# Causal attention units from the first query block to the last, with operands loaded by DMA per block and the mask added in two halves

### What is the reference?

```python
def proj(W, bias):
    return (jnp.einsum('bsd,ed->bse', x, W) + bias).reshape(b, s, H, DK).transpose(0, 2, 1, 3)
q, k, v = (proj(Wq, bq), proj(Wk, bk), proj(Wv, bv))
scores = jnp.einsum('bhqd,bhkd->bhqk', q, k) / np.sqrt(DK)
causal = jnp.tril(jnp.ones((s, s), dtype=bool))
scores = jnp.where(causal[None, None], scores, -1000000000.0)
attn = jax.nn.softmax(scores, axis=-1)
out = jnp.einsum('bhqk,bhkd->bhqd', attn, v)
```

### Which lines change?

The units run from the first query block to the last, the quads inside a block as before. The selecting matmuls and the copies out of PSUM are gone from the projection stage; the operands of all 16 heads are loaded from the stored parts by 12 DMAs per block of 512 tokens: those of block 0 are issued by SyncE and those of block 1 by ScalarE within the projection stage, those of blocks 2 and 3 by GpSimd after the fourth and the sixth unit's maxima. Twelve matmuls whose results nobody reads open the projection stage on TensorE. The mask of a diagonal tile is added by four matmuls with 64 rows and 256 columns instead of two with 128 rows and 512 columns; the two halves of the partitions serve the two heads. The steps behind a finished block (division, layer norm, router logits) run in the new order of blocks, and the turning of the last block's sums is put where the model finds room.

```diff
+def load_ops(eng, S, A, b):
+
+    eng.wait_ge(S.parts_out[b % 2], 32 * (b // 2 + 1))
+    for a in range(2):
+        at, heads = HEAD_B * a, slice(a, H, 2)
+        for count, row in ((3, 0), (2, 24), (1, 40)):
+            rows = slice(at + row, at + row + DK * count)
+            src = A["qk_parts"][1, 0:count, :, heads, blk(b)].rearrange("s d h t -> (s d) h t")
+            eng.dma_start(S.kop[rows, :, blk(b)], src).then_inc(S.ops_in[b], 16)
+            src = A["qk_parts"][0, 3 - count, :, heads, blk(b)].unsqueeze(0).to_broadcast([count, DK, NPAIR, TB])
+            eng.dma_start(S.qop[rows, :, blk(b)], src).then_inc(S.ops_in[b], 16)
 ...
+                if b == 0:
+                    sp.wait_ge(S.k_ones, NQ)
+                    load_ops(sp, S, A, 0)
 ...
-            def place(b):
-                for j in range(2):
-                    pe.wait_ge(part3, 2 * b + j + 1)
-                    for p in range(2):
-                        n = 4 * b + 2 * j + p
-                        if n >= 2:
-                            pe.wait_ge(placed, n - 1)
-                        for s in range(3):
-                            last = pe.matmul(pick_ps[n % 2][0:HEAD_B + KP, :], pick[:, j, p, s, :], parts[:, b % 2, j, s, :],
-                                             start=(s == 0), stop=(s == 2))
-                        last.then_inc(picked, 1)
 ...
-            turn(0)
-            turn(1)
-            project(0)
-            turn(2)
-            project(1)
-            turn(3)
-            place(0)
-            project(2)
-            place(1)
-            project(3)
-            place(2)
-            place(3)
+            pe.wait_ge(S.causal_in, 32)
+            pe.wait_ge(S.y_in[0], 32)
+            for _ in range(12):
+                pe.matmul(busy_ps[:, :], S.causal_t[:, 1, 0, :], S.causal_t[:, 1, :, :].rearrange("p r k -> p (r k)"), start=True, stop=True)
+            for b in range(NB):
+                turn(b)
+                project(b)
 ...
-            shift(0)
-            shift(1)
-            first_parts(0)
-            shift(2)
-            first_parts(1)
-            shift(3)
-            place(0)
-            for b in range(2, NB):
+            for b in range(NB):
+                shift(b)
                 first_parts(b)
-                place(b - 1)
-            place(NB - 1)
+            act.wait_ge(S.k_ones, NQ)
+            load_ops(act, S, A, 1)
 ...
-UNITS = [(i, g) for g in reversed(range(NB)) for i in range(NQ)]
+UNITS = [(i, g) for g in range(NB) for i in range(NQ)]
 ...
-    seen, mask, tail, move, round_trip = 0.06, 0.55, 0.17, 0.1, 6.0
+    seen, mask, tail, move, round_trip = 0.06, 0.3, 0.17, 0.1, 6.0
 ...
+            k = NU - NQ + len(unit_turns)
+            if n > NCH and k < NU - 1 and copied[k] is not None and pe > copied[k] + 0.3 and m not in late:
+                unit_turns[m] = k
 ...
+            def mask(banks, which):
+
+                for c in range(2):
+                    for a in range(2):
+                        h = half_rows(a)
+                        last = pe.matmul(banks[a].rearrange("p (r k) -> p r k", r=4)[:, :, blk(c, 64)], which[h, c, :], same[h, :, h],
+                                         start=False, stop=(c == 1))
+                        if c == 1:
+                            yield last
 ...
-                    for a in range(2):
-                        last = pe.matmul(bank[:, a, :], later[:, 0, :], same.rearrange("p r k -> p (r k)"), start=False, stop=True)
+                    for last in mask([bank[:, a, :] for a in range(2)], later_key):
+                        pass
 ...
-                        pe.matmul(banks[a][:, :], same[:, 0, :], later.rearrange("p r q -> p (r q)"),
-                                  start=False, stop=True).then_inc(st_ready, 1)
+                    for last in mask([banks[a][:, :] for a in range(2)], later_query):
+                        last.then_inc(st_ready, 1)
 ...
+                if u in (NQ - 1, NQ + 1):
+                    load_ops(pool, S, A, 2 + u // NQ)
```

More of the change, by code:

```diff
@@ L253, in _ @@
             sp.dma_start(S.bvB[:, :], A["bv"].to_broadcast([128, D])).then_inc(S.qkv_in, 16)
-            sp.dma_start(S.pick[:, :, :, :, :], A["pick"]).then_inc(S.qkv_in, 16)
-            sp.dma_start(S.one_col[:, :], A["one_col"]).then_inc(S.qkv_in, 16)
             sp.dma_start(S.causal_t[:, :, :, :], A["causal_t"]).then_inc(S.causal_in, 16)
@@ L968, in scatter @@
                                         None).then_inc(y_out[t % 3], 16)
-            pool.wait_ge(S.qkv_in, 64)
+            pool.wait_ge(S.qkv_in, 32)
             pool.tensor_tensor(S.wqkv[:, 2, :], S.wqkv[:, 2, :], S.gate_rows[:, 3, :], ALU.mult).then_inc(S.v_gated, 1)
@@ L1001, in stage_qkv @@
         ps = lambda n: ctx.enter_context(nc.psum_tensor(n, [128, TB], F32))
-        wqkv, bvB, pick, one_col = S.wqkv, S.bvB, S.pick, S.one_col
+        wqkv, bvB = S.wqkv, S.bvB
         rest = sb("qk_rest", [128, 2, 2, TB])
@@ L1007, in stage_qkv @@
         v_ps = [ps("v0"), ps("v1")]
-        pick_ps = [ps("pick0"), ps("pick1")]
+        busy_ps = ps("busy")
         sem = S.sem
@@ L1012, in stage_qkv @@
             sem("qk_mm"), sem("part1"), sem("rest_done"), sem("part2"), sem("part3"))
-        picked, placed = sem("picked"), sem("placed")
         v_mm, v_done = sem("v_mm"), sem("v_done")
@@ L1081, in _ @@
             load_y(act, 1)
-            act.wait_ge(S.k_ones, NQ)
             def shift(b):
@@ L1087, in shift @@
                                scale=S.mod[:, 6 + CA:7 + CA]).then_inc(S.h_ready, 1)
[L1089 to L1099, removed]
             def first_parts(b):
@@ L1106, in first_parts @@
                         act.wait_ge(S.parts_out[b % 2], 32 * (b // 2))
-                        act.wait_ge(picked, 4 * (b - 1))
                     act.activation(parts[:, b % 2, j, 0, :], qk_ps[j][:, :], ACT.Identity,
                                    bias=S.cols[:, BQ + j:BQ + j + 1]).then_inc(part1, 1)
-            shift(0)
-            shift(1)
-            first_parts(0)
-            shift(2)
-            first_parts(1)
-            shift(3)
-            place(0)
-            for b in range(2, NB):
+            for b in range(NB):
+                shift(b)
                 first_parts(b)
-                place(b - 1)
-            place(NB - 1)
+            act.wait_ge(S.k_ones, NQ)
+            load_ops(act, S, A, 1)
         @block.vector
@@ L1171, in later_parts @@
                         pool.wait_ge(S.parts_out[b % 2], 32 * (b // 2))
-                        pool.wait_ge(picked, 4 * (b - 1))
                     pool.tensor_copy(parts[:, b % 2, j, 1, :], rest[:, b % 2, j, :]).then_inc(part2, 1)
@@ L1217, with sums_at @@
 TURN_AT = {u: n for n, u in TURNS.items()}
-UNIT_TURNS = {2 * FIRST_STEP[_u + 1] + 2: _u for _u in range(NU - NQ, NU - 1)}
+def sums_at(u):
+    return u % 2 if u < NU - NQ else u - (NU - NQ)
 def chunk_columns(n):
@@ L1241, in interleave @@
     n, m, h = 0, 0, 0
-    slots, slot, late = [], [0, 0, 0], []
+    slots, slot, late, unit_turns = [], [0, 0, 0], [], {}
     while n <= NCH or m < 2 * NS or h < HALVES * NS:
@@ L1322, in interleave @@
     order = sorted([(rows[u] - round_trip, 0, u) for u in range(NU)] + ends)
-    return slots, [(kind, u) for _, kind, u in order], late
+    for k in range(NU - NQ + len(unit_turns), NU - 1):
+        unit_turns[2 * NS + k] = k
+    return slots, [(kind, u) for _, kind, u in order], late, unit_turns
 def early(eng, value):
@@ L1339, in stage_attention @@
         num, den = S.sd, S.hT[0]
-        o_sb = S.xc[:, 0:2 * TB].rearrange("p (a t) -> p a t", a=2)
+        o_sb = S.xc[:, :].rearrange("p (a t) -> p a t", a=NQ)
         chunk_max = sb("chunk_max", [128, 2, 4, NB + 1, 2, 2])
         causal_t, wr1 = S.causal_t, S.wr1
-        later, same = causal_t[:, 0, :, :], causal_t[:, 1, :, :]
+        later_key, later_query, same = causal_t[:, 0, 0:2, :], causal_t[:, 0, 2:4, :], causal_t[:, 1, :, :]
         neg_max = sb("neg_max", [128, 2, 4, 2, 2])
@@ L1357, in stage_attention @@
         o_zeroed = sem("o_zeroed")
-        ops_in = [None] + [sem(f"ops_in{i}") for i in range(1, NQ)]
         scores_ready, chunk_done = sem("scores_ready"), sem("chunk_done")
@@ L1372, in unit_sums @@
             return bank.rearrange("p (t j c) -> p t j c", t=4, c=VW)
-        slots, dma_order, late = interleave()
+        slots, dma_order, late, unit_turns = interleave()
         @block.sync
@@ L1391, in store @@
                 for j in range(QUAD):
-                    sp.dma_start(A["attn_sums"][QUAD * i + j, :, blk(g)], o_sb[32 * j:32 * j + VW, u % 2, :]).then_inc(o_out[u % 2], 16)
+                    sp.dma_start(A["attn_sums"][QUAD * i + j, :, blk(g)], o_sb[32 * j:32 * j + VW, sums_at(u), :]).then_inc(o_out[u % 2], 16)
             def sums(u):
@@ L1403, in _ @@
                     max_rows(u)
-                elif UNITS[u][1]:
+                elif UNITS[u][1] < NB - 1:
                     store(u)
```

(78 more changed lines are left out.)

### What does the profiler show before the change?

One profiled execution on the slowest core, in us unless ns is written; L12 is line 12 of the kernel. 1 busy time (PEld: TensorE's weight loads), 2 busy tenths in 40 slices (PEclk: granted clock), 3 DMA queues, 4 the chain that ended last, 5 costly groups with the idle time before them and its releaser, 6 DMA issues. The chain is left out here.

```text
span 880.7 us, 16804 instructions
## 1 busy us (share of the span) xinstructions
PE 691.7 (79%) x6365; PEld 342.2 (39%) x6399; DVE 588.4 (67%) x1133; ACT 431.2 (49%) x934; POOL 240.1 (27%) x327
## 2 busy tenths in 40 slices
PE   3857999778295579999999999999988863549991
PEld 2425579777251112222223222323334431126761
DVE  5595844333566988889889888788865328863432
ACT  2341415444162048789788888877766630001220
POOL 2472346777367600000000000000101000034742
PEclk9885899999797569899999999999999965668996
DMA  5001506555336900300000000001000104001404
GB/s 184 1 12 41 163 25 168 156 153 143 111 108 118 124 12 2 101 3 5 3 5 17 16 6 6 6 4 32 8 7 6 61 13 143 1 15 59 148 28 158
DMA packets 34961, 52.24 MB, mean 59 GB/s; under 512 B 8433, under 2 KB 16561, under 8 KB 34882
## 3 DMA queue, kind: packets, MB, share of 16 engines
q1 hardware_dynamic: 26914, 36.60, 13.5%
q0 software_dynamic: 6816, 12.47, 7.4%
q10 hardware_dynamic: 1152, 2.10, 0.6%
HBM read 39.90 MB, written 13.34 MB: 60 GB/s over the span
## 5 line engine op out<-in xcount | busy, mean ns | idle before, releaser
L1661 ACT ACTIVATE probs<-st 128x512 f32<-128x512 f32 (+3 forms) x640 | 306.1, 532 | 132.7 <-PE st L1487 111.5
L1588 DVE TENSOR_REDUCE chunk_max<-max 128x2 f32<-128x1024 f32 x192 | 224.3, 1217 | 21.7 <-PE max L1448 20.3
L1506 PE MATMUL o_acc<-probs,v_all 128*9 128x256 f32 (+3 forms) x2816 | 178.0, 342 | 6.3 <-ACT xc_s L1653 4.5
L1448 PE MATMUL max<-kop,qop 48*128 48x512 bf16 (+3 forms) x576 | 103.7, 378 | 29.3 <-DVE chunk_max L1588 19.0
L1487 PE MATMUL st<-qop,kop 51*128 51x512 bf16 (+3 forms) x576 | 104.9, 361 | 10.7 <-ACT probs L1661 7.2
L1690 POOL CAST max_parts<-neg_max 128x16 bf16<-128x16 f32 x16 | 3.2, 203 | 335.6 <-DVE neg_max L1599 335.6
L1506 PEld LDWEIGHTS o_acc<-probs,v_all 128*9 128x9 f32 x2816 | 46.8, 90 | 88.0 <-issue 43.6
L1883 ACT ACTIVATE act_g<-g_ps 128x320 f32<-128x320 f32 x32 | 14.0, 437 | 114.2 <-PE u_ps L1845 114.2
L1487 PEld LDWEIGHTS st<-qop,kop 51*128 51x128 bf16 x576 | 28.1, 93 | 103.0 <-ACT probs L1661 93.8
L1448 PEld LDWEIGHTS max<-kop,qop 48*128 48x128 bf16 x576 | 26.8, 96 | 92.1 <-DVE chunk_max L1588 46.7
L820 PE MATMUL hid<-x_slots,w 128*128 128x128 f32 x312 | 43.2, 283 | 15.4 <-issue 15.4
(11 more groups left out here) (319 smaller groups left out, 1049.3 us busy)
## 6 DMA issues: line engine op xcount, KB each, us to landing
w<-in_wx SPq DMA_DIRECT2D x39, 258.0 KB, 3.0
qk_parts<-parts_sb SPq DMA_DIRECT2D x8, 384.0 KB, 2.5
w_all<-in_wx SPq DMA_DIRECT2D x8, 320.0 KB, 4.7
qop<-qk_parts POOLq DMA_DIRECT2D x36, 64.0 KB, 7.3
h_rows<-hn SPq DMA_DIRECT2D x8, 256.0 KB, 2.3
xc_s<-y_two SPq DMA_DIRECT2D x8, 256.0 KB, 5.4
y_second<-y_two ACTq DMA_DIRECT2D x8, 256.0 KB, 5.9
y_two<-in_zeros SPq DMA_DIRECT2D x1, 2048.0 KB, 9.5
```

Of the source, the lines that this page charges most:

```text
L1448: last = pe.matmul(bank[:, a, k * width:(k + 1) * width], S.qop[rows(a), 2 * i + p, blk(4 * g + r, 128)], S.kop[rows(a), 2 * i + p, TB * c ...
L1506: last = pe.matmul(o_ps[32 * j:32 * j + VW, start:stop], S.v_all[:, tile, QUAD * i + j, :], probs[:, s % NPROBS, j, start:stop], start=(fi ...
L1588: dve.tensor_reduce(own[:, r, 2 + c, p, :], bank[:, :, :], AX.X, ALU.max).then_inc(chunk_done, 1)
L1661: act.activation(probs[:, s % NPROBS, j, off:TB], st_ps[n % 3][:, off:TB], ACT.Exp, scale=DK ** -0.5).then_inc(st_free, 1)
```

### What were the times without the change?

| | before |
|---|---|
| time, median of 3 runs | 883.77 us |
| the profiled execution's own time | 882.54 us |
| its span | 880.7 us |
| TensorE busy | 691.7 us (79%) |
| VectorE busy | 588.4 us (67%) |
| ScalarE busy | 431.2 us (49%) |
| GpSimd busy | 240.1 us (27%) |
| projection stage, first transpose | 238.77 us |
| attention stage, first matmul | 270.93 us |
| first and last exponential | 316.58 us, 715.3 us |
| logits of the second router copied | 726.94 us |

### What was predicted before the run?

The prediction took TensorE to bind the middle of the attention stage. Its terms, -28 - 2 + 7 + 5 + 10 - 13 - 6, summed to -27 us: 857 us, 836 to 876 in 8 of 10 cases.

### Faster or slower?

New time over old: 1.040, so slower.

The kernel takes 918.38 us (median of 4 runs, 916.41 to 922.95) against 883.85: a ratio of 1.040, 95% interval 1.035 to 1.045. It became 34.5 us slower.

The account below looks back on a forecast made before the run.

Parts of the forecast that it names:

- the projection stage, counted as 2 us gained: Projection stage: placing matmuls and copies leave it, but their end was close to that of the splits, so minus 2 us.
- the way to the other side: Attention stage: VectorE becomes the bound, start and end cancel, loads add a little, 890 us; slower was given 0.06.
- The start of the stage, minus 28 us: Attention stage's start: a small first unit lets ScalarE start some 17 us in, after 45 us before: minus 28 us.
- The mask, minus 13 us: Diagonal tiles' masks on TensorE: 64 pairs of 512-column matmuls become concurrent 256-column pairs, 0.2 us saved each: minus 13 us.
- What the order gives back, plus 16 us net: Attention stage: costs of the new order of units, plus 7, plus 5 and plus 10, less 6 us.
- plus 7: Attention stage's start: the 45 us held about 12 us of full-speed TensorE work, the 17 us some 5: plus 7 us.
- plus 5: Attention stage's end: a large unit stands alone, about 36 us of exponentials over some 31 us of TensorE work: plus 5.
- the 10 us for VectorE's gaps: Middle of the attention stage: VectorE, 87% busy there, must run nearly without gaps: plus 10 us.
- minus 6: Attention stage's end: the four small units no longer end it and overlap with reductions, which may give 6 us.

### Why was the prediction wrong?

The forecast was 857 us, 27 less; the kernel takes 918.38 us, 34.5 more. The main cause is the shape of the new operand loads. They write 8, 16 or 24 rows each, the q ones mostly from a source repeated two or three times, and those of block 0 ran at 71 GB/s with 0.30 of the DMA engines busy while the compute engines waited. With loads of the same number and bytes that write 48 rows each (of other vectors, the same amount of work) the kernel took 884.1 us, 34.3 less, with 0.89 of the DMA engines busy.

- **The step that failed: the projection stage, counted as 2 us gained.** The sum looked at the matmuls and copies that leave this stage and put the loads that come into it at nothing, though they were twelve DMAs for each block, two blocks of them ahead of the stage's end; only the way to the other side named them, as adding "a little". The stage's end moved from 270.9 to 298.3 us: 27.3 us lost. The chain is block 0's loads, then block 1's stores behind them in the same queue, then ScalarE's 24.35 us wait for those stores, then ScalarE's own twelve loads, then the end of the stage. The order in the queue is not the root: with the loads of block 0 issued behind all stores, ScalarE's wait was 2.1 us, TensorE then waited 48.7 us for the loads, and the kernel took 923.8 us. The repeated source is part of it: with one DMA for each copy instead, the kernel took 907.6 us, 10.8 less; how the rest divides between the rows of a load and the number of loads stays open. The Trainium skill, DMA: Bandwidth & Descriptors, Rules for kernel authors, says that an outermost dimension of c copies confines a whole DMA to at most c engines; these traces agree in direction, with 0.30, 0.56 and 0.89 of the engines busy for the repeated source, for one DMA a copy and for 48 rows.
- **A cost that the sum did not have: what stands in the queue of the max rows.** A unit's row maxima come back through DRAM as rows of the q operand, on the queue that also takes a 2 MB fill of zeros for a later stage. In descending order the fill went out during long units, and TensorE's waits for these max rows came to 0.2 us. In ascending order it goes out among the shortest units, whose max rows are waited for at once: the next store of them took 21.0 us to land and TensorE stood 13.3 us. With the fill moved behind the twelfth unit the kernel took 908.7 us, 9.7 less. A second wait of 7.8 us, behind GpSimd's loads, was not foreseen either.
- **The start of the stage, minus 28 us: right.** From the first matmul to the first exponential it takes 15.9 us instead of 45.65, 29.8 less.
- **The mask, minus 13 us: right.** Alone on the kernel before it measured 870.7 us, a ratio of 0.985 (0.980 to 0.990), 13.1 us. That it pays in full bears out that TensorE bounds the middle of the stage in the kernel before.
- **What the order gives back, plus 16 us net (plus 7, 5 and 10, minus 6): too small.** With loads of 48 rows and the late fill together the kernel took 874.6 us, a ratio of 0.990 (0.986 to 0.993), no better than with the mask alone. Its stage still begins 2.6 us later than before and takes 444.3 us instead of 456.0, 11.7 less, and the mask is worth some 13 of that. So the 29.8 us gained at the start are given back within the stage whole. The term that was mis-sized is the 10 us for VectorE's gaps. The prediction counted the some 10 us from a unit's last reduction to its first exponential once, at the start of the stage. In ascending order they stand open again at the three changes of block, where the larger unit holds VectorE longer (37.6 us for the last block's first unit, 27.9 for one of the block before): ScalarE ran dry there for 6.7, 8.8 and 10.4 us, 26 in all, and the kernel before has no wait of ScalarE for scores over 2.5 us behind its first. This is read from the trace and from the comparison of the two kernels; the order alone, without the new loads, was not run, and the plus 7, plus 5 and minus 6 were not measured one by one.
- **The way to the other side that was named, VectorE as the bound and 890 us, was not the one that happened.** It does describe why the order brings nothing; the slower time came from DMA.

### What carries over to other kernels?

When a change replaces compute with DMAs, price the DMAs by how many engines their shape keeps busy, and follow what queues behind them up to the next barrier; bytes and issue times alone gave no warning here. When units are reordered, look again at everything that shares a queue with their short round trips: the same 2 MB fill left TensorE 0.2 us of waiting for max rows beside long units and cost 9.7 us of time beside short ones. An earlier start of one engine in a chain of balanced engines is worth nothing if the new order makes it wait as long later: look for every place where the round trip that was saved at the start opens again.

### What did the runs show of the hardware?

The time that SyncE or ScalarE spends on issuing a DMA is not a constant: nine of the twelve q loads took 0.65 to 0.75 us, but with earlier ones of these loads outstanding single k loads held SyncE for 3.66 us and ScalarE for 4.85 us, and the 12 KB store of max rows behind the 2 MB fill held SyncE for 17.39 us instead of 0.31. SyncE's and ScalarE's queues with such loads side by side did not add up: 82 GB/s for both, against 71 for SyncE's alone.
